# Decoder layer: transposition of the maxima behind the first value products, context matrices split in attention's last steps, last layer norm by tile

### Which function is being tuned?

```python
def reference(x, ids, ctx, Wqa, Wqb, Wkva, Wkvb, Wo, gate_w, w1, w2, w3, ws1, ws2, ws3):
    # x: (4, 512, 512) float32, ctx: (4, 512, 512)
    x = x + attention(layernorm(x), Wqa, Wqb, Wkva, Wkvb, Wo)
    x = x + id_experts(layernorm(x), ids, ctx)
    x = x + routed_ffn(layernorm(x), gate_w, w1, w2, w3, ws1, ws2, ws3)
    return x

def attention(x, Wqa, Wqb, Wkva, Wkvb, Wo):
    # q, k: 32 plain and 64 rotary columns a head; v: 32
    scores = einsum('bnhd,bmhd->bhnm', q, k) / sqrt(96)
    probs = softmax(where(causal, scores, min))
    return einsum('bhnm,bmhd->bnhd', probs, v).reshape(b, n, 512) @ Wo

def id_experts(x, ids, W):          # W[e]: 512 x 512, gate, up and down in one
    e = min(clip(ids, 0, 24999) // 6250, 3)
    return (silu(x @ W[e].T) * (x @ W[e].T)) @ W[e].T
```

### What does the change do?

In a step, the last two maxima products stand one place earlier and `shifts` stands ahead of `values(n, 1)`. The slots QT and KT and the arena become regions that live through the id expert block. The context matrices are loaded into the arena in steps 11 and 12, two in each, and not one in each of the steps 12 to 15. In steps 14 and 15, as soon as the step's scores have read their half of the slots, ScalarE writes the high parts of two matrices there and VectorE subtracts them from the arena in place. In the last batch, mean, root, norm and scatter go tile by tile inside attention, where the second block had the scatter. The third block gets a buffer of its own where it used the arena.

```diff
@@ -152,8 +152,7 @@
         kst = sb("kst", [P, SEQ])
         kpt = sb("kpt", [ROPE, 2, SEQ])
         kps = kpt[:, 0, :]
-        QT = sb("QT", [P, 2 * GROUP, SEQ])
-        KT = sb("KT", [P, 2 * GROUP, SEQ])
+        QT, KT = keep.slots[:, 0:2 * GROUP, :], keep.slots[:, 2 * GROUP:, :]
         V = sb("V", [P, TB, DIM])
         PT = [sb(f"PT{j}", [P, GROUP, SEQ - j * P]) for j in range(TB)]
         negmax = sb("negmax", [P, TB, GROUP])
...
@@ -368,10 +370,18 @@
                 divide_part(t)
                 low_part(t - 1)
             low_part(TB - 1)
-            inverse_root(BATCH - 1, mv2, var2, rstd2, s_mv2, s_p2, s_rs2)
-            positions(BATCH - 1)
-            pool.wait_ge(keep.s_clr_b, 16 * (NB_B - 1))
+            b = BATCH - 1
+            positions(b)
             pool.wait_ge(s_pc, BATCH)
+            for t in range(TB):
+                pool.wait_ge(s_mv2, b * TB + t + 1)
+                g.tensor_tensor(out=var2[:, t:t + 1], in0=mv2[:, t, 1:2], in1=epsc[:, t:t + 1], op=ALU.add).then_inc(s_p2, 1)
+                pool.wait_ge(s_p2, b + t + 1)
+                g.tensor_tensor(out=rstd2[:, t:t + 1], in0=var2[:, t:t + 1], in1=half[:, t:t + 1], op=ALU.pow).then_inc(s_rs2, 1)
+                if t > 1:
+                    scatter_tile(b, t - 2)
+            for t in (TB - 2, TB - 1):
+                scatter_tile(b, t)
 
 
         @block.vector
@@ -468,6 +478,13 @@
                 if w % NG:
                     dve.wait_ge(s_tv, pj.count["Wo", w - 1, t])
                 v.tensor_tensor(out=rows(w // NG, t), in0=ps[:, :], in1=rows(w // NG, t), op=ALU.add).then_inc(s_tv, 1)
+
+            def ctx_low(n):
+                for i, e in enumerate((n % 2, n % 2 + 2)):
+                    raw = keep.arena[:, e * DC * DIM:(e + 1) * DC * DIM].rearrange("p (c n) -> p c n", c=DC)
+                    dve.wait_ge(keep.s_high, 2 * (n - (GROUPS - 2)) + i + 1)
+                    v.tensor_tensor(out=raw.bitcast(F32R), in0=raw, in1=keep.slots[:, e * DC:(e + 1) * DC, :],
+                                    op=ALU.subtract).then_inc(keep.s_low, 1)
 
             def ln2_stats(b, t):
                 dve.wait_ge(s_tv, pj.count["Wo", b * NG + NG - 1, t])
@@ -525,6 +542,8 @@
                     place_tokens(do)
                 if gi == 0 and n > 0 and b + 1 < BATCH:
                     ln1_norm(b + 1)
+                if n == GROUPS - 1:
+                    ctx_low(n)
                 if w >= 0:
                     for t in range(TB):
                         add(w, t)
@@ -539,22 +558,30 @@
                     ln2_norm(b - 1)
                 if gi == 3 and b + 2 < BATCH:
                     ln1_stats(b + 2)
+                if n == GROUPS - 2:
+                    ctx_low(n)
             last = GROUPS - 1
             for t in range(TB):
                 tokens = slice(t * P, (t + 1) * P)
                 dve.wait_ge(s_sm, 2 * last + 2)
                 dve.wait_ge(s_og, last)
                 v.reciprocal(rinv[:, tokens], SUM[:, tokens]).then_inc(s_ri, 1)
+            def last_norm(t):
+                b = BATCH - 1
+                if t == 0:
+                    dve.wait_ge(s_scat, b * (16 * TB) + 16)
+                dve.wait_ge(s_rs2, b + t + 1)
+                v.tensor_scalar(out=xo[:, t, :], in0=rows(b, t), scalar1=mv2[:, t, 0:1], scalar2=rstd2[:, t:t + 1],
+                                op0=ALU.subtract, op1=ALU.mult).then_inc(s_xo, 1)
+
             for t in range(TB):
                 add(last, t)
-                if t > 0:
-                    ln2_stats(BATCH - 1, t - 1)
+                ln2_stats(BATCH - 1, t)
                 if t > 1:
-                    ln2_aggregate(BATCH - 1, t - 2)
-            ln2_stats(BATCH - 1, TB - 1)
-            ln2_aggregate(BATCH - 1, TB - 2)
-            ln2_aggregate(BATCH - 1, TB - 1)
-            ln2_norm(BATCH - 1)
+                    last_norm(t - 2)
+                ln2_aggregate(BATCH - 1, t)
+            for t in (TB - 2, TB - 1):
+                last_norm(t)
 
 
         @block.scalar
@@ -623,12 +650,21 @@
                 else:
                     for c in range((n - 4) * 3, (n - 4) * 3 + 3):
                         clear_c(act, keep, pad, c)
-                if n >= GROUPS - EX_B:
-                    e, words = n - (GROUPS - EX_B), DC * DIM
+                if n in (GROUPS - 5, GROUPS - 4):
+                    words = DC * DIM
                     act.wait_ge(s_wl, DC)
                     act.wait_ge(s_tv, pj.count["kpe", BATCH - 1])
-                    act.dma_start(keep.arena[:, e * words:(e + 1) * words],
-                                  ext["ctxT"][:, e * words:(e + 1) * words]).then_inc(keep.s_ctx, 16)
+                    for e in (0, 2) if n == GROUPS - 5 else (1, 3):
+                        act.dma_start(keep.arena[:, e * words:(e + 1) * words],
+                                      ext["ctxT"][:, e * words:(e + 1) * words]).then_inc(keep.s_ctx[e], 16)
+
+            def ctx_high(n):
+
+                act.wait_ge(s_st, NF * (n + 1))
+                for e in (n % 2, n % 2 + 2):
+                    act.wait_ge(keep.s_ctx[e], 16)
+                    a.copy(keep.slots[:, e * DC:(e + 1) * DC, :].bitcast(F32R),
+                           keep.arena[:, e * DC * DIM:(e + 1) * DC * DIM].rearrange("p (c n) -> p c n", c=DC)).then_inc(keep.s_high, 1)
 
             assert CLEARS_C * (BATCH - 1) == 3 * (GROUPS - 4)
             copy_tile(xT[:, 0, :], "xT", 0, 0)
@@ -673,6 +709,8 @@
                 exps(n, 10)
                 if m < GROUPS:
                     maxima(m)
+                if n >= GROUPS - 2:
+                    ctx_high(n)
                 if gi == 0 and b + 1 < BATCH:
                     copy_tile(xT[:, 0, :], "xT", b + 1, 0)
                     copy_tile(xT[:, 2, :], "xT", b + 1, 2)
@@ -886,17 +924,17 @@
                 if follow:
                     maxima(m, 8)
                 scores(n, 10)
+                if follow:
+                    maxima(m, 9)
                 values(n, 0)
                 if follow:
-                    maxima(m, 9)
+                    maxima(m, 10)
                 first_sums(n)
-                if follow:
-                    maxima(m, 10)
                 if g == 2 and b + 1 < BATCH:
                     kpe(b + 1)
-                values(n, 1)
                 if follow:
                     shifts(m)
+                values(n, 1)
                 if out:
                     if w == 0:
                         pe.wait_ge(s_wl, DC)
...
@@ -1284,11 +1323,10 @@
 def id_expert_block(nc, ext, keep):
 
     with ExitStack() as ctx:
-        ctxT = keep.arena[:, :].rearrange("p (e c n) -> p e c n", e=EX_B, c=DC)
-        high, low = (ctx.enter_context(nc.sbuf_tensor(n, [P, EX_B, DC, DIM], F32R)) for n in ("ctx_high", "ctx_low"))
+        high = keep.slots[:, :, :].rearrange("p (e c) n -> p e c n", e=EX_B).bitcast(F32R)
+        low = keep.arena[:, :].rearrange("p (e c n) -> p e c n", e=EX_B, c=DC).bitcast(F32R)
         quarters = [keep.xn[:, p * DIM:(p + 1) * DIM] for p in range(4)]
         ex = Experts(nc, ctx, keep, "b", high, high, (0, DIM), (0, DIM), quarters[0:2], w_low=low, y=quarters[2:4])
-        s_high, s_low = (ctx.enter_context(nc.semaphore(n)) for n in ("ctx_high_ready", "ctx_low_ready"))
         stored = [ctx.enter_context(nc.semaphore(f"b_stored{p}")) for p in range(2)]
         block = ctx.enter_context(nc.Block())
         PAIRS = NB_B // 2
@@ -1298,13 +1336,6 @@
 
         def at(view, j):
             return view[j, :, :] if isinstance(j, int) else view[bass.ds(j, 1), :, :].rearrange("a p d -> (a p) d")
-
-        @block.gpsimd
-        def _(pool):
-            for t in range(TB):
-                nc.gpsimd.indirect_dma_start(
-                    out=keep.xs_b, out_offset=bass.IndirectOffsetOnAxis(ap=keep.pos_cur[:, t:t + 1].bitcast(U32), axis=0),
-                    in_=keep.xn[:, t * DIM:(t + 1) * DIM], in_offset=None).then_inc(keep.s_xs_b, 16)
 
         @block.sync
         def _(sp):
@@ -1344,9 +1375,6 @@
                     ex.copy_xT(act, it + 1, p)
                 y_out(it, p)
 
-            act.wait_ge(keep.s_ctx, 16 * EX_B)
-            for e in range(EX_B):
-                nc.scalar.copy(high[:, e, :, :], ctxT[:, e, :, :]).then_inc(s_high, 1)
             ex.copy_xT(act, 0, 0)
             ex.copy_xT(act, 0, 1)
             ex.silu(act, 0, 0)
@@ -1364,11 +1392,6 @@
 
         @block.vector
         def _(dve):
-            for e in range(EX_B):
-                dve.wait_ge(s_high, e + 1)
-                nc.vector.tensor_tensor(out=low[:, e, :, :], in0=ctxT[:, e, :, :], in1=high[:, e, :, :].bitcast(F32),
-                                        op=ALU.subtract).then_inc(s_low, 1)
-
             def step(it, p, more):
                 nit, np_ = (it, 1) if p == 0 else (it + 1, 0)
                 ex.aT_low(dve, it, p)
...
@@ -1961,9 +1984,11 @@
     with ExitStack() as ctx:
         keep = Keep(nc, ctx, ext)
         setup_block(nc, ext, keep)
```

(25 more changed lines are left out.)

### Where does the old version spend its time?

One profiled execution on the slowest core, in us unless ns is written; L12 is line 12 of the kernel. 1 busy time (PEld: TensorE's weight loads), 2 busy tenths in 40 slices (PEclk: granted clock), 3 DMA queues, 4 the chain that ended last, 5 costly groups with the idle time before them and its releaser, 6 DMA issues. The chain is left out here.

```text
span 1102.2 us, 14495 instructions
## 1 busy us (share of the span) xinstructions
PE 961.8 (87%) x3938; PEld 515.1 (47%) x3939; DVE 476.7 (43%) x1250; ACT 314.2 (29%) x596; POOL 377.0 (34%) x353
## 2 busy tenths in 40 slices
PE   4798998899898998999279998399888999999993
PEld 2344454455445553454168887134333444444441
DVE  4556565766767664674722332463552000000000
ACT  1033232323333332333323332133111232332321
POOL 2543344455644363448400000430352223233231
PEclk9798999999999998999679999599998999999997
DMA  7732444334522254553023332352574454554542
GB/s 295 168 85 65 81 87 62 68 71 90 129 59 62 54 128 88 116 144 110 35 95 133 120 129 90 92 166 96 185 268 169 103 95 88 100 87 95 91 80 38
DMA packets 50813, 118.93 MB, mean 108 GB/s; under 512 B 6160, under 2 KB 6160, under 8 KB 48976
## 3 DMA queue, kind: packets, MB, share of 16 engines
q1 hardware_dynamic: 28336, 63.97, 24.8%
q0 software_dynamic: 11216, 29.76, 12.2%
q10 hardware_dynamic: 11216, 24.65, 6.1%
HBM read 47.18 MB, written 50.07 MB: 88 GB/s over the span
## 5 line engine op out<-in xcount | busy, mean ns | idle before, releaser
L784 PE MATMUL scoresT<-QT,KT 97*128 97x128 f32 (+3 forms) x512 | 170.5, 441 | 16.8 <-DMA QT<-negs 14.3
L603 ACT ACTIVATE PT<-scoresT 128x512 f32<-128x512 f32 (+1 forms) x176 | 98.1, 559 | 181.5 <-PE scoresT L786 171.4
L1198 PE MATMUL c_H<-w,c_xT 128*128 x312 | 143.6, 603 | 0.9 <-issue 0.2
L457 DVE CUSTOM_DVE_ANT_0 maxima<-maxima,masked 128x128 f32<-128x128 f32 (+3 forms) x256 | 121.4, 506 | 51.1 <-PE maxima L761 49.4
L1253 DVE TENSOR_TENSOR c_a<-c_H,c_sil 128x256 f32<-128x256 f32 x51 | 21.6, 424 | 224.4 <-ACT c_sil L1234 224.4
L784 PEld LDWEIGHTS scoresT<-QT,KT 97*128 97x128 f32 x512 | 86.2, 192 | 57.1 <-issue 30.4
L1198 PE MATMUL c_Y<-w,c_aT 128*128 (+1 forms) x204 | 96.2, 594 | 1.8 <-ACT c_aT L1240 0.9
L761 PE MATMUL maxima<-KT,QT 96*128 96x128 f32 (+3 forms) x256 | 90.2, 406 | 1.6 <-DVE negmax L457 1.3
L1198 PEld LDWEIGHTS c_H<-w,c_xT 128*128 128x128 f32 x312 | 56.1, 189 | 62.5 <-issue 61.5
L270 POOL TENSOR_TENSOR rot<-rot 128x512 f32<-128x512 f32 x16 | 20.3, 1270 | 167.6 <-DVE rot L438 167.6
L1624 POOL DMA_INDIRECT out<-c_y,tokens_cur x39 | 61.3, 1572 | 39.0 <-POOL tokens_cur L1620 32.6
(11 more groups left out here) (229 smaller groups left out, 1601.2 us busy)
## 6 DMA issues: line engine op xcount, KB each, us to landing
xn<-xs_c SPq DMA_DIRECT2D x39, 288.0 KB, 3.4
xs_c<-pad ACTq DMA_DIRECT2D x36, 288.0 KB, 2.5
QT<-rot SPq DMA_DIRECT2D x32, 256.0 KB, 5.0
w<-in_w SPq DMA_DIRECT2D x8, 1024.0 KB, 5.6
xn<-xs_b SPq DMA_DIRECT2D x19, 256.0 KB, 2.6
ys_b<-xn ACTq DMA_DIRECT2D x19, 256.0 KB, 2.1
xs_b<-pad ACTq DMA_DIRECT2D x18, 256.0 KB, 2.6
w<-in_w SPq DMA_DIRECT2D x9, 512.0 KB, 3.5
```

Source lines behind the costliest of these rows:

```text
L457: last = v.tensor_tensor_reduce(out=part, in0=part, in1=masked[:, SEQ - w:], scale=1.0, scalar=LOWEST, op0=ALU.add, op1=ALU.max, accum_out ...
L603: a.activation(PT[j][:, heads[0]:heads[-1] + 1, :], ST[i % 2][:, 0:len(heads) * w].rearrange("p (h q) -> p h q", q=w), ACT.Exp).then_inc(s ...
L784: te.matmul(ps[:, x * w:(x + 1) * w], KT[0:QROW + 1, slot, j * P:(j + 1) * P], QT[0:QROW + 1, slot, j * P:], start=(x == 0), stop=False)
L1198: last = self.nc.tensor.matmul(out, l, r, start=(c == 0 and n == 0), stop=(c == chunks - 1 and n == len(terms) - 1))
```

### What were the times without the change?

| what | us |
|---|---|
| time, median of 3 runs (lowest, highest) | 1108.12 (1107.21, 1109.6) |
| the profiled execution's own time | 1103.95 |
| its span | 1102.2 |
| TensorE busy in the span | 961.8 (87%) |
| TensorE busy from 520 to 540, granted clock | 10.56, 0.84 |
| TensorE busy from 540 to 560, granted clock | 4.85, 0.50 |
| TensorE busy from 560 to 580, granted clock | 18.05, 0.89 |
| waits of the maxima's transposition (L770) for VectorE, 85 to 515 us | 1.8 in 11 |

### What happened to the run time?

Run time went up by 0.72%.

The changed kernel takes 1117.2 us (median of 8 runs, 1114.99 to 1119.63); the kernel before takes 1110.88 us beside it (8 runs, 1104.98 to 1113.65). The ratio is 1.0072, interval 1.0051 to 1.0094: about 8 us slower by the ratio (the two medians differ by 6.3 us). The profiled execution took 1118.91 us with a span of 1117.2 us.

What follows compares the result with a forecast made beforehand. Different engines were taken to set the pace in the two places changed, with TensorE idle between attention and the first expert stage. Terms -7.5 + 4 + 1 - 0.5 = -3 us gave 1105.0 us, range 1099.0 to 1110.5.

Steps and rivals of the forecast that it cites:

- The other two subtractions fall into VectorE's idle stretch and cost little.: End of attention: two of VectorE's four subtractions were to fill its idle time; little cost, no figure given.
- I expect the end of attention about 4 us later: Two subtractions, 2.2 us, ahead of four reciprocals delay GpSimd's division and key additions; 4 us lost.
- The way to the other side: Rival, last steps: subtractions also slow GpSimd, 8 us lost and not 4, kernel 1111 us; slower was given 0.21.
- The gap: Between attention and first expert stage: load issued 7.5 to 8 us after the old last statistic; 7.5 us gained.
- The maxima: Attention steps: transposition 0.4 us sooner in five, 2 us gained; TensorE waits 0.3 us in ten, 3 us lost.
- The loads: ScalarE in attention: removing two late transfer issues gives about 1.5 us, doubling the earlier ones takes 1 us.

### Why was the prediction wrong?

The prediction gave 1105.0 us (1099.0 to 1110.5), 3 us faster; the kernel became about 8 us slower by the ratio of 1.0072 (1117.2 us against 1110.88).

**Main cause: the four subtractions of VectorE in attention's last two steps cost 10 us.** The changed kernel without them takes 1106.02 us (0.9981 of the kernel before, interval 0.9956 to 1.0006) where with them it stands at 1.0072. In the traces their price is 7.3 us in the last step (26.7 us between the later sums of steps 14 and 15 against 19.4), 1.9 us from there to the load of rows, and 0.9 us to the first id product. Without them the shorter gap gives 6.1 us, and the first thirteen steps take about as much (3.7 us from step 0 to 10 and 2.8 us from step 10 to 13), so the kernel stands about where it did.

**The step that failed: "The other two subtractions fall into VectorE's idle stretch and cost little."** The step counted only VectorE, and GpSimd was not idle there: the sums wait for its key additions. With both operands in SBUF the second pair took 8.05 us and held the additions at 5.48 and 5.64 us against 3.46 and 3.80. From the start of the additions to the sums that is 11.3 us and not 7.5. An operation with one SBUF operand in the same place left them at 3.48 and 3.77 us and gave 3.5 us back. With the pair moved between the output additions the sums came no sooner (26.5 us), since the work excludes itself in either order. Nor did the pair fall into the idle stretch: it waits for ScalarE's roundings and starts 15.0 us behind the sums of step 14, and the first output addition, which ends the idle stretch, comes at 16.5 us in the kernel before and at 15.6 without subtractions. So the output additions came late as well, TensorE waited 5.35 us for them, and the granted clock stood at 0.50 from 535 to 550 us, where it was 1.00 and 0.66 in the same work without subtractions. That is the 1.9 us behind the sums.

The Trainium skill says under "SBUF — State Buffer", section "Who interferes with whom", that VectorE with two SBUF inputs contends with a GpSimd instruction that reads SBUF. The traces agree, with 8.05 us for 4.5 us of subtractions. The same section of the Trainium skill lists such an operation as one that did not stall a DMA, and infers the reason, that descriptor generation needs the write interface. Here an indirect store took 4.43 us beside the first pair and 0.97 us beside the statistics, so for this store the measurement decides; it also reads its positions from SBUF, and no run here parts the two.

**The other pair: "I expect the end of attention about 4 us later".** Two subtractions of 4.48 us stand ahead of the reciprocals that GpSimd's division waits for. The key additions start 15.4 us behind the sums of step 14 and not 11.9, which is 3.5 us, and 3.8 us with statistics of 4.84 us in the subtractions' places. The size was right, the account of it incomplete. GpSimd's stores, one of them slowed to 4.43 us, ended at 524.44 us, beside the reciprocals' end at 524.35, so GpSimd would have been late by about as much with the reciprocals in time.

**The way to the other side was named, and its sum does not come out.** The prediction said in one sentence that subtractions may slow GpSimd, with 8 us lost in the last steps, and gave 1111 us as the end; with 8 in the place of 4 its own terms give 1109. The last step lost 7.3 us. What it left out is behind that: the wait for the output additions, and the lower clock after it.

**The gap: the mechanism was right, its gain too large.** The load was to come 7.5 to 8 us behind the point at which the last statistic used to end, 12.5 us behind the sums, so at 20.0 to 20.5 us. It came at 23.4 us, and at 21.4 without the subtractions; before, it was 27.5. That is 4.1 us gained, or 6.1, not 7.5. The terms, without the subtractions: 0.7 us for the norms ahead of the last statistic (forecast 1), 5.2 from there to the end of the last store (4.9), and 3.0 from there to the load of rows (1.8). With them the last statistic itself came 1.9 us later, at the low clock.

**The maxima: the forecast was 2 us gained and 3 lost, and at equal clocks the net was near that.** At a granted clock of 1.00 the new order costs 0.4 us in five steps, 2.1 us in all, and from step 7 to 8, at 0.95 with and without it, it gains 0.3 us (36.1 to 35.8). The transposition is 0.55 us sooner, the output products are 0.40 us later, and TensorE's waits for the last maxima grew from 1.8 to 6.4 us. The waits for the negated maxima fell from 14.3 to 12.3 us with the order alone and to 13.2 in the changed kernel. The totals from step 0 to 10 differ by more, 2.5 to 4 us (316.5 to 317.5 us against 313.5 and 314.0). The excess lies in the first of these steps (33.0 to 34.6 us against 32.9 and 33.0), which is not explained here, and in stretches at the lower clock. Whether the order brings those about is open. Alone on the kernel before the order gave 1109.96 us against 1106.43, ratio 1.0017 with an interval of 0.9990 to 1.0044, so its price in the kernel's time stays open too.

**The loads: a gain expected, none found.** Taking the late issues off ScalarE was to give 1.5 us; without them and without subtractions the last step took 19.4 us as before. Doubling the issues in steps 11 and 12 was to take 1 us. The five traces with doubled loads take 86.4 to 87.8 us from step 10 to 13, the three with late loads 84.7 to 85.0. Of that, 1.3 us lie in the stretch to step 11 (26.1 us against 24.8 with the same maxima order, at a clock of 1.00), and 1.1 to 1.4 us more only in those four of the five in which the clock to step 12 was 0.90 and not 0.95. This rests on the traces alone: the one run that had late loads in the changed kernel had a clock fall elsewhere, and its time says nothing on them.

**Why moving the split bought nothing.** With the norm by tile kept and the split put back at the head of the id block the kernel took 1113.76 us, ratio 1.0064. Before, the split ran beside the scatter and was over at 551.49 us, just ahead of the load at 551.90. With the scatter drawn into attention it starts behind it, and the first product comes 12.0 us behind the load and not 5.2. The split was nearly free in its old place only because of the scatter that stood beside it; the change took that cover away. Splitting beside the scatter inside attention was not tried.

### What carries over to other kernels?

Before work goes into an engine's idle stretch, see what its neighbour does there: here an operation of VectorE with two operands in SBUF was paid for by the GpSimd additions and the store beside it (5.48 and 5.64 us against 3.46 and 3.80), and they were on the path, so the idle time wasn't free. See also that the work is ready when the idle stretch begins. When one part of a gap is shortened, ask what was hiding behind it, for it needs a new place. A product order that moves a short link of a chain forward must be priced by what stands still meanwhile: 0.55 us sooner for one, 0.40 us later for all behind it.

### What did the hardware show that was not expected?

- Exclusion by whole instructions, not sharing: in the changed kernel 7.3 us of key additions and 4.5 us of subtractions begun within 0.4 us of each other ended 11.7 us after the first began. The first subtraction, begun ahead of the addition, took about its 2.2 us (2.5 to the start of the next); the second, begun while the addition ran, took 5.52.
- A wait of 1.54 us ahead of 484.92 us was followed by some 17 us at the lower clock, worth 7.3 us of step 14, in the changed kernel with the old maxima order and late loads. One of 1.32 us at the same place in the kernel before was followed by none, and neither was one of 1.54 us a step earlier in the same trace. That kernel took 1120.19 us though it was ahead of the changed one up to step 13, so a comparison of whole times under 1% needs a look at the granted clock.
- An id block whose first load stands behind a scatter issued in the block before was entered late: 3.0 us from the end of the last store's issue (559.45 us) to the load, where it was 1.8 us with both in one block.
